# A transformer block on one core: another order of loads and splits at the start, and no border between attention and perceptron

## The chip, the cores and the metric

The kernel runs on one core of a Trainium2 chip. The metric is the device time of one execution in microseconds (us), the median over repeated runs. A profile of one execution shows when each instruction of each engine began and ended. The engines are named as the profile names them: PE (TensorE) multiplies matrices, PEld loads its weights, DVE (VectorE), ACT (ScalarE) and POOL (GpSimd) do element-wise work, SP (SyncE) issues data transfers (DMAs); SPq, ACTq and PEq are the engines' sequencers. PEclk is the TensorE clock that was granted, as a share of full speed.

## The reference, cut to what matters

```
x: (16, 256, 512) f32, mask: (16, 512), Wq, Wk, Wv: (256, 256)
per batch:  Q, K, V = W @ x            (16 heads of 16)
            att = softmax over keys of (Q K^T / 4 + b) * m + (1 - m) * -1e30
            y   = att V                -> (512, 256), transposed to (256, 512)
wq = ternary_quant(w)                  (groups of 64; w_gate_up (4096, 512), w_proj (512, 2048))
gate, up = split(y @ wq_gate_up^T)     (2048 each)
h   = silu(gate) * up;  hn = h / sqrt(mean(h * h) + eps)
out = x + hn @ wq_proj^T
```

## The kernel before, in words

Each f32 factor of a product is split into two parts of the type that TensorE multiplies in one pass: a cast copy (`xh`, `w_h`, `first_h`) and the rest (`xl`, `w_l`, `first_l`), and a product is made of two or three passes over these. The program has two blocks, `attention` and `feed_forward`; each has an instruction list for each engine, and between the blocks all engines meet.

**Start of the attention block.** SP loads x of batch 0 (`xs`), then the three weights (`w_nat`), the masks, and rows that hold constants. PE waits for all three weights and transposes them into three PSUM banks (L709 to L716). ACT casts the transposed weights (`w_h`, L495); `rest_of_w` on DVE subtracts (L586), with the mask bias (L592 to L605) worked out between its three calls. POOL splits x of batch 0 (`split_x(0)`, L420, L422). PE then projects the queries and keys of batch 0 in four halves (`project_qk`, order 0, 2, 1, 3; 0 and 1 are queries, 2 and 3 keys) and the values (`project_v`). ACT and DVE copy and split the halves; `first_rest` on DVE subtracts (L618). SP stores the parts in memory (`store_first`, L284, to `parts_d`) and loads them back in another layout (`load_side`, L293, L294; heads in pairs, four groups g), with the mask bias from memory (`load_bias`, L299). DVE fills the constant columns of `vx`. Products of batch 0 can begin when the query side, the key side and the bias of group 0 are in `qk`.

**Attention.** For each batch there are four stages of eight units. In a unit, PE multiplies two 50-row products (`max_bank`, L833), whose row maxima DVE takes (L637), and from the third stage on two 52-row products (L806) of an earlier group, whose exponentials ACT takes (L532); the eight `values` products (L843) come at every other unit. Seven PSUM banks (`ring`) go round by a plan made ahead. The maxima of a group are transposed (`turn_max`, L738), copied by ACT (`copy_max`, L525), split by POOL (L439, L441) and loaded as two more rows of `qk` (`load_max`, L323); the 52-row products wait for these. In some units PE does another piece of work (`TURNS`): projections for the next batch, transposes of the output. In batch 0, ACT issues the stores of two halves of batch 1 (`store_parts`, L246). The quantization of the perceptron's weights runs beside the attention.

**The end of the attention block and the perceptron.** PE finishes the last `values`, waits for the copy `av_s` (L537) and makes sixteen transposes (`turn_y`, L742) into four banks; DVE divides (`y_tile`, L646, L648), and SP stores the last y. Then the second block begins: for each pair of batches sixteen tiles f of gate and up products (L1166), `project` of the tile before (L1152), Silu on ACT (L1024), h on DVE (L1080), its split on ACT and DVE (L1030, L1084), a sum of squares on POOL. In the first pair, the transposed weights beyond the first nine tiles are still cast (L1106, L975, `cast_proj` L1040).

Of the kernel before, what the change touches and what calls it, by code (L numbers as in the profile page):

```python
# [19 lines left out]
F32 = mybir.dt.float32  # L20
# [6 lines left out]
P = 128  # L27
# [27 lines left out]
CHUNKS = 3  # L55
WG = T // QUANT
# [38 lines left out]

Shared = namedtuple("Shared", "wgu wp gu_n p_n yf yh yl gate_in up_in proj_in gate_cast up_cast y_in y_lead y_split y_out")
# [13 lines left out]
def attention(nc, at, shared, x, mask, wq, wk, wv, b, w_gate_up, w_proj, parts_d, bias_d, y_d, wgu_d, wp_d):  # L110
    with ExitStack() as ctx:  # L111
        gu_n, p_n, wgu, yf, yh, yl = shared.gu_n, shared.p_n, shared.wgu, shared.yf, shared.yh, shared.yl
        gate_in, up_in, proj_in, gate_cast, up_cast = shared.gate_in, shared.up_in, shared.proj_in, shared.gate_cast, shared.up_cast
        y_in, y_lead, y_split, y_out = shared.y_in, shared.y_lead, shared.y_split, shared.y_out
        def sb(name, shape, dt=F32):
            return ctx.enter_context(nc.sbuf_tensor(name, shape, dt))

        def sem(name):
            return ctx.enter_context(nc.semaphore(name))

        ident = sb("ident", [P, P])
        w_h = at("w_h", [P, 3, CT, C], F32R, 152)
        w_l = at("w_l", [P, 3, CT, C], F32R, 160)
        mask_all = at("mask_all", [NB, T], F32, 158)
        b_col = sb("b_col", [NB, 1])
        bias_f = at("bias_f", [NB, 2, T], F32, 0)
        bias_p = at("bias_p", [NB, 2, T], F32R, 4)
        xs = at("xs", [P, CT, T], F32, 128)
        xh = at("xh", [P, CT, T], F32R, 132)
        xl = at("xl", [P, CT, T], F32R, 136)  # L130
        mask_b = at("mask_b", [P, 2, T], F32, 140)
        qk_f = at("qk_f", [P, 2, T], F32, 8)
        parts = at("parts", [P, 2, 2, T], F32R, 144)

        qk = (at("qk_even", [P, 2, HP, T], F32R, 96), at("qk_odd", [P, 2, HP, T], F32R, 168))
        shift_row = at("shift_row", [2, T], F32, 166)
        vx = at("vx", [P, 2, TT, NH, 2 * DH], F32, 68)
        neg_max = sb("neg_max", [P, 2, GH * TT])
        max_f = sb("max_f", [GH * TT, P])
        max_p = sb("max_p", [GH * TT, 2, P], F32R)  # L140
# [1105 lines left out]
```

## Time and profile before

| | |
|---|---|
| three runs | 1609.28, 1611.53, 1614.15 us, median 1611.53 |
| profiled execution | 1609.68 us, of which the span is 1607.8 |
| busy in the span | PE 97%, DVE 62%, ACT 59%, POOL 42% |
| mean granted clock of TensorE | 0.989 |

The span runs from the first to the last instruction; the profiled execution is 1.9 us longer, and all places in the trace are counted from the span's start. A busy TensorE is not one at its peak, since the ends of its pipelined products are modelled.

### The profile page before, as it was taken

The numbers are of one execution on the slowest core, as the hardware profiler recorded it, in microseconds if no ns is written. First come the engines' busy times: TensorE is split into PE (matmuls) and PEld (weight loads), VectorE is DVE, ScalarE is ACT, GpSimd is POOL, SyncE is SP. The second block draws the span as 40 slices with busy tenths as digits, with TensorE's granted clock in tenths as the row PEclk, the third lists the DMA queues.
The fourth block names the chain that finished last, engine by engine and source line by source line (L and its number), as shares of the span: only waits on it lengthen the run. The fifth ranks groups of instructions, "written<-read, shape, count | busy, mean of one in ns | idle before, by whom it ended". The sixth has DMA issues, their size and how long they took to land. (4 is left out here: it accounts for less than half of the span.)

```text
span 1607.8 us, 24697 instructions
## 1 busy us (share of the span) xinstructions
PE 1562.0 (97%) x8332; PEld 971.4 (60%) x8332; DVE 1002.2 (62%) x1709; ACT 947.0 (59%) x1858; POOL 672.4 (42%) x696
## 2 busy tenths in 40 slices
PE   5899999999999999999999899999999999999998
PEld 4444444444444444444443688888888888888886
DVE  5888898899888988898899522323232322222242
ACT  2587778777877787778788543333333433333332
POOL 2544654465446544554435332424232332323222
PEclk8799999999999999999999999999999999999999
DMA  6555544564456445645475200201010010201010
GB/s 187 154 152 156 164 134 138 156 175 131 139 149 176 135 139 148 179 127 145 126 183 126 77 27 27 79 1 54 26 52 26 27 51 0 78 0 52 0 53 27
DMA packets 126872, 159.79 MB, mean 99 GB/s; under 512 B 39312, under 2 KB 64656, under 8 KB 126768
## 3 DMA queue, kind: packets, MB, share of 16 engines
q1 hardware_dynamic: 126224, 157.44, 34.9%
q8 instruction: 54, 0.88, 0.2%
q10 hardware_dynamic: 544, 1.05, 0.2%
q14 instruction: 50, 0.41, 0.1%
HBM read 94.14 MB, written 56.69 MB: 94 GB/s over the span
## 5 line engine op out<-in xcount | busy, mean ns | idle before, releaser
L637 DVE TENSOR_REDUCE neg_max<-ring 128x1 f32<-128x512 f32 x1024 | 648.1, 684 | 88.1 <-PE ring L833 88.0
L532 ACT ACTIVATE probs<-ring 128x512 f32<-128x512 f32 x1024 | 558.0, 597 | 160.6 <-PE ring L806 155.7
L982 POOL TENSOR_TENSOR ssq<-ssq,sq 128x512 f32<-128x512 f32 x119 | 166.6, 1400 | 443.2 <-ACT sq L1032 443.2
L1080 DVE TENSOR_TENSOR h<-up_ps,silu 128x512 f32<-128x512 f32 x128 | 88.6, 692 | 404.1 <-PE up_ps L1166 326.0
L843 PE MATMUL av_ps<-probs,vx 128*32 128x512 f32 x2048 | 274.5, 608 | 2.3 <-ACT probs L532 2.3
L1030 ACT ACTIVATE hh<-h 128x512 fp32r<-128x512 f32 x128 | 81.0, 633 | 249.5 <-DVE h L1080 249.5
L833 PE MATMUL ring<-qk_even 50*128 50x512 f32 x512 | 198.2, 475 | 13.2 <-DMA qk_even<-parts_d 10.6
L833 PE MATMUL ring<-qk_odd 50*128 50x512 f32 x512 | 199.2, 457 | 3.7 <-DVE neg_max L637 0.9
L1166 PE MATMUL gate_ps<-yh,wgu 128*128 128x512 f32 x512 | 199.3, 389 | 2.3 <-PEq L111 2.3
L1166 PE MATMUL gate_ps<-yl,wgu 128*128 128x512 f32 x512 | 199.2, 389 | 0.0
L1166 PE MATMUL up_ps<-yh,wgu 128*128 128x512 f32 x512 | 199.2, 389 | 0.0
L1166 PE MATMUL up_ps<-yl,wgu 128*128 128x512 f32 x512 | 199.2, 389 | 0.0
L1152 PE MATMUL out_ps<-wp,hh 128*128 128x512 f32 x508 | 198.4, 391 | 0.0
L1152 PE MATMUL out_ps<-wp,hl 128*128 128x512 f32 x508 | 197.7, 389 | 0.0
L806 PE MATMUL ring<-qk_even 52*128 52x512 f32 x512 | 186.0, 456 | 7.0 <-DMA qk_even<-max_p 5.0
L1024 ACT ACTIVATE silu<-gate_ps 128x512 f32<-128x512 f32 x128 | 76.7, 599 | 190.9 <-PE gate_ps L1166 190.9
L806 PE MATMUL ring<-qk_odd 52*128 52x512 f32 x512 | 181.2, 450 | 3.2 <-DVE neg_max L637 1.4
L833 PEld LDWEIGHTS ring<-qk_even 50*128 50x128 f32 x512 | 85.1, 192 | 142.6 <-ACT probs L532 97.9
L833 PEld LDWEIGHTS ring<-qk_odd 50*128 50x128 f32 x512 | 85.0, 184 | 136.3 <-ACT probs L532 104.1
L1084 DVE TENSOR_TENSOR hl<-h,hh 128x512 fp32r<-128x512 f32 x128 | 88.7, 693 | 88.0 <-ACT hh L1030 88.0
L432 POOL CAST parts<-qk_f 128x512 fp32r<-128x512 f32 x60 | 36.6, 610 | 226.8 <-DVE qk_f L611 131.3
L1166 PEld LDWEIGHTS gate_ps<-yh,wgu 128*128 128x128 f32 x512 | 96.1, 188 | 22.5 <-issue 2.5
(104 smaller groups left out, 2220.2 us busy)
## 6 DMA issues: line engine op xcount, KB each, us to landing
parts_d<-parts SPq DMA_DIRECT2D x116, 256.0 KB
qk_even<-parts_d SPq DMA_DIRECT2D x128, 128.0 KB
qk_odd<-parts_d SPq DMA_DIRECT2D x128, 128.0 KB
xs<-in_x_dram SPq DMA_DIRECT2D x16, 512.0 KB, 3.8
wf<-in_L_ffn_w_gate_up_dram SPq DMA_DIRECT2D x32, 256.0 KB, 2.8
qk_even<-parts_d SPq DMA_DIRECT2D x128, 64.0 KB
qk_odd<-parts_d SPq DMA_DIRECT2D x128, 64.0 KB
y_d<-y_s SPq DMA_DIRECT2D x16, 512.0 KB, 3.9
```

Of the source, the lines that this page charges most:

```text
L532: act.activation(probs[:, k, 2 * half + odd, :], bank[:, :], ACT.Exp).then_inc(exp_done, 1)
L637: dve.tensor_reduce(out=neg_max[:, par, c:c + 1], in_=bank[:, :], axis=AX.X, op=ALU.max, negate=True).then_inc(max_done, 1)
L806: pe.matmul(ring[BANK[batch, ("sc", unit, odd)]][:, :], qk[gpar][rows, 1, pair, P * k:P * k + P], qk[gpar][rows, 0, pair, :], start=True, ...
L833: pe.matmul(ring[BANK[batch, what]][:, :], qk[par][rows, 0, pair, P * q:P * q + P], qk[par][rows, 1, pair, :], start=True, stop=True).then ...
L843: last = pe.matmul(av_ps[32 * h:32 * h + 32, :], vx[:, par, k, GH * g + h, :], probs[:, k, h, :], start=(k == 0), stop=(k == TT - 1), tile ...
L982: pool.tensor_tensor(ssq[:, par, :], ssq[:, par, :], sq[:, f % 2, :], ALU.add).then_inc(ssq_done, 1)
L1024: act.activation(silu[:, f % 2, :], gate_ps[f % 2][:, :], ACT.Silu).then_inc(silu_done, 1)
L1030: act.activation(hh[:, f % 2, :], h[:, f % 2, :], ACT.Copy).then_inc(hh_done, 1)
L1080: dve.tensor_tensor(h[:, f % 2, :], up_ps[f % 2][:, :], silu[:, f % 2, :], ALU.mult).then_inc(h_done, 1)
L1084: dve.tensor_tensor(hl[:, f % 2, :], h[:, f % 2, :], hh[:, f % 2, :], ALU.subtract).then_inc(hl_done, 1)
L1152: last = pe.matmul(out_ps[i][:, :], part[:, f % 2, P * i:P * i + P], wp[:, f, :], start=(f == 0 and part is hh), stop=(f == FT - 1 and par ...
L1166: last = pe.matmul(bank[f % 2][:, :], wgu[:, f, side, k, :], part[par][:, k, :], start=(k == 0 and part is yh), stop=(k == KT - 1 and part ...
```

## The change

It does these things.
- SP loads Wq first, then x, then Wk and Wv; each weight has its own semaphore, and PE transposes each when it has landed.
- x of batch 0 is split by ACT and DVE and no longer by POOL. DVE's order is: x, `rest_of_w(0)`, `rest_of_w(1)`, the mask bias, then the key halves, with `rest_of_w(2)` behind the copy of the first.
- POOL fills `vx` and subtracts the query halves.
- `load_bias` and `load_max` may be issued by any queue: ACT issues `load_bias` of group 0 behind half 2, and `load_max(0, 0, 0)` in unit 11 of batch 0. SP loads group 1's two sides before it stores halves 1 and 3.
- Behind the value projection PE makes twenty products whose result nobody reads.
- The two blocks become one. The perceptron's banks are the same eight that the attention uses. The last sixteen transposes come behind the first tile's gate and up products, the last four y tiles behind the first tile on DVE, and the first `project` waits for these. SP no longer waits for the last y's store before it loads the y of the next pair. Casts that overwrite memory still in use wait for its readers (`probs_free`, `sums_free`).

Cut to its core, at one indentation for lines that only moved in or out:

```
+KEEP_WARM = 20
...
@@ attention, sync
-    sp.dma_start(xs[:, :, :], x[0].rearrange("(k p) t -> p k t", p=P)).then_inc(x_in, 16)
     for i, w in enumerate((wq, wk, wv)):
-        sp.dma_start(w_nat[:, i, :, :], w.rearrange("(k p) c -> p k c", p=P)).then_inc(weights_in, 16)
+        sp.dma_start(w_nat[:, i, :, :], w.rearrange("(k p) c -> p k c", p=P)).then_inc(weights_in[i], 16)
+        if i == 0:
+            sp.dma_start(xs[:, :, :], x[0].rearrange("(k p) t -> p k t", p=P)).then_inc(x_in, 16)
...
-    store_first(0, 1)
-    store_first(2, 2)
-    sp.wait_ge(bias_stored, 16)
-    load_bias(0, 0, 0)
+    store_first(0)
+    store_first(2)
     sp.wait_ge(first_out[0], 32)
     load_side(0, 0, 0)
     sp.wait_ge(first_out[2], 32)
     load_side(0, 1, 0)
-    store_first(1, 3)
-    store_first(3, 4)
-    load_bias(0, 0, 1)
     load_side(0, 0, 1)
     load_side(0, 1, 1)
-    load_bias(0, 0, 2)
-    load_bias(0, 0, 3)
+    store_first(1)
+    store_first(3)
+    for g in (1, 2, 3):
+        load_bias(sp, 0, 0, g)
...
-        if first:
-            load_max(0, 0, 0)
...
@@ attention, gpsimd
-    split_x(0)
+    pool.memset(vx[:, :, :, :, DH:2 * DH], 0.0).then_inc(v_fill, 1)
+    pool.wait_ge(v_fill, 1)
+    pool.memset(vx[:, :, :, :, DH:DH + 1], 1.0).then_inc(v_fill, 1)
+    for i in range(2):
+        pool.wait_ge(first_lead, 2 * i + 1)
+        pool.wait_ge(first_copied, i + 1)
+        pool.tensor_tensor(first_l[i], first_f[i], first_h[i], ALU.subtract).then_inc(first_split[i], 1)
...
@@ attention, scalar
+    act.wait_ge(x_in, 16)
+    for k in range(CT):
+        act.activation(xh[:, k, :], xs[:, k, :], ACT.Copy).then_inc(x_lead, 1)
...
+        if i == 2:
+            act.wait_ge(bias_stored, 16)
+            load_bias(act, 0, 0, 0)
...
+                if batch == 0 and unit - 2 in turns and turns[unit - 2] == ("max", 0):
+                    load_max(act, 0, 0, 0)
...
@@ attention, vector
+    for k in range(CT):
+        dve.wait_ge(x_lead, k + 1)
+        dve.tensor_tensor(xl[:, k, :], xs[:, k, :], xh[:, k, :], ALU.subtract).then_inc(x_split, 1)
     rest_of_w(0)
+    rest_of_w(1)
     dve.wait_ge(const_in, 32)
...
-    rest_of_w(1)
...
-    rest_of_w(2)
...
     for n, i in ((1, 2), (3, 3)):
...
-        first_rest(n - 1, i - 2)
-        first_rest(n, i)
-    dve.memset(vx[:, :, :, :, DH:2 * DH], 0.0).then_inc(v_fill, 1)
-    dve.wait_ge(v_fill, 1)
-    dve.memset(vx[:, :, :, :, DH:DH + 1], 1.0).then_inc(v_fill, 1)
+        if i == 2:
+            rest_of_w(2)
+        dve.wait_ge(first_lead, n + 1)
+        dve.tensor_tensor(first_l[i], first_f[i], first_h[i], ALU.subtract).then_inc(first_split[i], 1)
...
@@ attention, tensor
-    pe.wait_ge(weights_in, 48)
     for i in range(3):
+        pe.wait_ge(weights_in[i], 16)
...
     project_v(1, ring[5])
+    for _ in range(KEEP_WARM):
+        pe.matmul(av_ps[:, :], w_h[:, 0, 0, 0:P], w_h[:, 1, :, :].rearrange("p k o -> p (k o)"), start=True, stop=True)
...
-    wait(pe, max_copied, 4 * NB)
-    wait(pe, av_copied, 4 * NB)
-    for i in range(TT):
-        turn_y(i, ring[i])
+
+def last_turns(pe):
+    pe.wait_ge(max_copied, 4 * NB)
+    pe.wait_ge(av_copied, 4 * NB)
+    for i in range(TT):
+        for g in range(NG):
+            last = pe.transpose(ring[i][:, P * g:P * g + P], av_s[:, g, P * i:P * i + P], ident[:, :])
+        last.then_inc(y_turned, 1)
...
+def last_done(eng):
+    eng.wait_ge(y_done, TT * NB)
...
@@ feed_forward, sync
     sp.wait_ge(y_split, KT)
-    sp.wait_ge(y_out, 16 * NB)
     load_y(sp, y_d, shared, 1)
...
@@ feed_forward, vector
             tile(n, f, inverse_of_last=(f == 1 and not first))
+            if first and f == 0:
+                for i in range(TT):
+                    last_y.tile(dve, i)
...
@@ feed_forward, tensor
         if first:
             pe.wait_ge(proj_cast, f + 1)
+            if f == 0:
+                last_y.done(pe)
...
                 last.then_inc(ready, 1)
+            if first and f == 0:
+                last_y.turns(pe)
```

`last_y.tile` is `y_tile` of before for the last batch; `last_y.turns` and `last_y.done` are the two functions above.

## Rows read from the trace of the kernel before

**Rows 1.** Page, part 1: busy time and share of the span, PE's instructions.

```profile
PE 1562.0 (97%) x8332; PEld 971.4 (60%) x8332; DVE 1002.2 (62%) x1709; ACT 947.0 (59%) x1858; POOL 672.4 (42%) x696
```

**Rows 2.** Stretch table: length, busy us by engine, PEclk, DMA share, GB/s.

```profile
82.00:136.00 54.00, 53.38 (x334) 23.79 (x328) 48.85 (x88) 43.04 (x89) 28.70 (x33) 1.00 0.57 155
```

**Rows 3.** Chain that ended last: start, length, engine, line; eight products.

```profile
1034.61 1.81 PE up_ps L1166 x8
```

**Rows 4.** PE's waits: who ended them, us in total, times, longest.

```profile
PE ring L833 <- DMA qk_even<-parts_d: 10.6, 3, 8.9
...
PE ring L806 <- DMA qk_even<-max_p: 5.0, 2, 4.6
...
PE gate_ps L1166 <- PEq L111: 2.3, 1, 2.3
```

**Rows 5.** Timeline to 30 us: start, length, engine, line, operation, idle before.

```profile
4.65 0.61 POOL L420 CAST xh<-xs 128x512 fp32r<-128x512 f32 x1 [3.16 <-DMA xs<-in_x_dram]
...
7.17 2.79 PE L714 MATMUL ring<-ident,probs 128*128 128x128 f32 x12 [7.17 <-DMA probs<-in_L_cond_Wv_dram]
...
8.93 0.69 DVE L586 TENSOR_TENSOR w_l<-ring,w_h 128x512 fp32r<-128x512 f32 x1 [7.52 <-ACT w_h L495]
...
9.67 0.79 PE L723 MATMUL ring<-xh,w_h 128*128 128x512 f32 x1
...
13.77 0.34 SPq L327 DMA_DIRECT2D bias_d<-bias_p  x1
...
15.27 3.34 SPq L284 DMA_DIRECT2D parts_d<-probs  x4
...
18.65 2.77 SPq L299 DMA_DIRECT2D qk_even<-bias_d  x2
...
24.11 0.30 SPq L293 DMA_DIRECT2D qk_even<-parts_d  x1
...
28.39 2.34 PE L833 MATMUL ring<-qk_even 50*128 50x512 f32 x8 [8.89 <-DMA qk_even<-parts_d]
```

**Rows 6.** Page, part 5: an ACT cast of 128x512; busy, mean ns.

```profile
L1030 ACT ACTIVATE hh<-h 128x512 fp32r<-128x512 f32 x128 | 81.0, 633 | 249.5 <-DVE h L1080 249.5
```

**Rows 7.** DMA issues to 30 us: count, KB, us from issue to landing.

```profile
bias_d<-bias_p SPq DMA_DIRECT2D x1, 64.0 KB, 4.9
```

**Rows 8.** Stretch table, two stretches of four us; PEclk third from the end.

```profile
20.00:24.00 4.00, 0.00 (x0) 0.00 (x0) 1.06 (x2) 1.72 (x5) 3.33 (x4) 0.74 0.65 210
...
60.00:64.00 4.00, 4.00 (x17) 1.55 (x16) 2.32 (x5) 2.21 (x5) 2.65 (x3) 0.50 0.12 32
```

**Rows 9.** Stretch table, batch 0 from the first reduce; DVE is third.

```profile
52.52:69.22 16.70, 15.15 (x64) 7.55 (x64) 10.61 (x19) 10.02 (x20) 10.21 (x11) 0.59 0.44 139
29.19:69.22 40.03, 33.51 (x120) 17.80 (x118) 33.29 (x59) 14.08 (x28) 16.60 (x19) 0.66 0.61 168
69.22:80.44 11.22, 11.04 (x75) 5.01 (x75) 10.12 (x19) 9.10 (x20) 8.08 (x10) 1.00 0.47 134
```

**Rows 10.** Timeline, 36 to 69 us: the maxima of group 0, unit 24.

```profile
36.78 4.78 ACTq L246 DMA_DIRECT2D parts_d<-parts  x4
...
42.29 0.45 POOL L441 TENSOR_TENSOR max_p<-max_f,max_p 16x128 fp32r<-16x128 f32 x1
...
47.87 2.78 SPq L323 DMA_DIRECT2D qk_even<-max_p  x4
...
53.90 0.79 PE L806 MATMUL ring<-qk_even 52*128 52x512 f32 x2 [4.59 <-DMA qk_even<-max_p]
...
68.69 0.49 PE L833 MATMUL ring<-qk_even 50*128 50x512 f32 x1
```

**Rows 11.** Timeline at the border, 891 to 898 us.

```profile
891.26 1.07 PE L843 MATMUL av_ps<-probs,vx 128*32 128x512 f32 x8 [0.70 <-ACT probs L532]
...
893.14 1.94 PE L742 MATMUL ring<-ident,av_s 128*128 128x128 f32 x16 [0.81 <-ACT av_s L537]
...
895.96 0.42 DVE L648 TENSOR_TENSOR y_s<-ring,rsum 128x256 f32<-128x256 f32 x1
...
897.41 0.47 PE L1166 MATMUL gate_ps<-yh,wgu 128*128 128x512 f32 x1 [2.33 <-PEq L111]
```

More of the change, by code:

```diff
@@ L93 @@
 BANK, BEFORE = place_banks()
+Parts = namedtuple("Parts", "sync gpsimd scalar vector tensor")
+LastY = namedtuple("LastY", "probs_free sums_free turns tile done")
 Shared = namedtuple("Shared", "wgu wp gu_n p_n yf yh yl gate_in up_in proj_in gate_cast up_cast y_in y_lead y_split y_out")
@@ new lines, in feed_forward @@
+    silu_done = sem("silu_done")
+    h_done = sem("h_done")
+    hh_done = sem("hh_done")
+    hl_done = sem("hl_done")
+    sq_done = sem("sq_done")
+    ssq_done = sem("ssq_done")
+    ssq_summed = sem("ssq_summed")
+    ones_done = sem("ones_done")
+    inv_step = sem("inv_step")
+    inv_done = sem("inv_done")
+    proj_used = sem("proj_used")
+    raw_done = sem("raw_done")
+    res_done = sem("res_done")
+    res_out = sem("res_out")
+    proj_cast = sem("proj_cast")
+    last_used = sem("last_used")
@@ new lines, in feed_forward, with sync_part, load_x, store @@
+    last_raw = sem("last_raw")
+    last_done = [sem(f"last_done{i}") for i in range(4)]
+    sp_passed = sem("mlp_sp_passed")
+    pool_passed = sem("mlp_pool_passed")
+    def sync_part(sp):
+        def load_x(n):
+            sp.dma_start(xt[:, :, :], x.rearrange("(n a) (k p) d -> n p (a k) d", a=2, p=P)[n]).then_inc(x_in, 16)
+        def store(n):
+            wait(sp, res_done, 4 * n + 8, sp_passed)
+            sp.dma_start(out.rearrange("(n a) (k p) d -> n p (a k) d", a=2, p=P)[n], res[:, :, :]).then_inc(res_out, 16)
+        sp.wait_ge(y_split, KT)
+        load_y(sp, y_d, shared, 1)
+        sp.wait_ge(gate_cast, FT)
+        sp.wait_ge(up_cast, FT)
+        load_x(0)
+        with sp.Fori(0, PAIRS - 2) as n:
+            wait(sp, y_split, KT * (n + 2), sp_passed)
+            load_y(sp, y_d, shared, n + 2)
+            store(n)
+            load_x(n + 1)
+        store(PAIRS - 2)
+        load_x(PAIRS - 1)
+        for i in (1, 2, 3, 0):
+            sp.wait_ge(last_done[i], 1)
+            sp.dma_start(out.rearrange("(n a) (k p) d -> n p (a k) d", a=2, p=P)[PAIRS - 1, :, i, :], res[:, i, :]).then_inc(res_out, 16)
+        sp.wait_ge(res_out, 16 * PAIRS + 48)
@@ L1192, in adaln_ffn @@
+    return Parts(sync_part, gpsimd_part, scalar_part, vector_part, tensor_part)
 def adaln_ffn(nc, x, mask, wq, wk, wv, b, w_gate_up, w_proj, out):
```

1790 lines of the change are left out of this document (884 added, 906 removed).

## The prediction

> **What bounds the kernel now.** I read the page's first part, then the busy time by stretches, then TensorE's waits, then the two ends in the timeline. The first shows one engine near its limit: TensorE busy for 97% of the span [rows 1]. The stretch table says how to use that: in a 54 us piece of the attention stage (about one batch) TensorE works 53.38 us at full granted clock, while VectorE works 48.85 [rows 2]. In the perceptron stage eight products take 1.81 us end to end [rows 3]. Nothing in this change touches those middles. So what an end of the kernel gives up moves everything behind it, and the time can only come from the few places where TensorE stands still. The wait list names them: 10.6 us for the first query and key rows, 4.6 of the 5.0 us for `max_p`, both in batch 0, and 2.3 us at the border between the two blocks [rows 4].
>
> **Term A, the first rows.** Now x is loaded first and the transposes wait for all three weights (7.17). The first projection starts at 9.67 [rows 5], and the first 50-row product at 28.39, after 8.89 us idle [rows 5]. Between them lies one chain: projection, split, store to `parts_d`, load back. SP's store issue ends at 15.27 + 3.34 = 18.61; the load of the second side starts at 24.11, when that store has landed (5.5 us later); the product follows 4.28 us after that [rows 5].
>
> The change starts the transposes of each weight on its own. x, the second load, should land when the first two loads (the same bytes) do, an estimate of 5.4 us: x alone was there at 4.65, all four at 7.17 [rows 5]. Two x casts on ACT (0.63 each, an ACT cast of this shape [rows 6]), then x's second subtraction and `rest_of_w(0)` on VectorE (0.69 each [rows 5]) put the first projection at about 5.4 + 1.3 + 1.4 = 8.1 us, 1.5 us earlier. The bounds are 0 (x lands with the last weight) and 2.5 (9.67 - 7.17: nothing but that wait is left out). Behind it `rest_of_w(1)` comes directly after `rest_of_w(0)`, ahead of the bias work, so the second projection no longer waits for it; the subtraction of half 0 goes from VectorE to POOL, out of the way of half 2's (0.69 saved); `rest_of_w(2)` steps in front of half 2's subtraction (0.69 lost). I take 1.7 us for the whole chain, between 0 and 3.
>
> What is moved past whom: `load_bias` for group 0 leaves SP, where two issues took 2.77 us [rows 5], for ACT. That is worth nothing on the path, because SP stood waiting at 24.11 for a landing anyway. On ACT it is a wait in front of other work: the bias store is issued at about 12 us instead of 13.77 and lands 4.9 us later [rows 5, 7], so ACT is held until 17, issues for 2.8, then does half 1's two copies, half 3's cast (0.63 each) and the four v copies, whose price I put at most at a full cast each: done by 24.3. TensorE needs the v copies before the first rows, at 26.7. Cover: 2.4 us; past that each us of ACT is a us of A. Halves 1 and 3 are stored later than their splits need, but behind group 1's loads on SP, and group 2 is not read before 47 us. The memsets of vx on POOL are not in the trace; 2176 columns at a cast's 0.61 per 512 [rows 5] are 2.6 us, ended long before POOL's first subtraction.
>
> **The twenty products.** At 1.81 / 8 = 0.227 us [rows 3] they take 4.5 us, at the half clock 9.1. The projections ended at 28.39 - 8.89 = 19.5 [rows 5]; moved up they end near 17.8, and the twenty at 22.3, or 26.9 at half clock: hidden under the wait for the rows, at worst 0.2 us of it. What they give is the clock: TensorE did nothing after 19.5, and the granted clock, 0.74 of full speed as a mean over 20 to 24 us, shows that it fell inside that stretch [rows 8]. From 22.3 to 26.7 TensorE again idles 4.4 us, so I expect the rows to meet the lower level (1.2 GHz) once more, and the products to be worth 0. Upper bound: VectorE's pauses behind slow projections, part of term B.
> The Trainium skill, "TensorE: Matmul & The Clock Gate", Part 1, says that the slow clock is the default and activity releases it. By that rule the products keep the rows at 2.4 GHz if nothing idle follows them, and the row at 20 to 24 us agrees that idling lets it fall. Either way the sum changes by less than a microsecond, since VectorE paces those units.
>
> **Term B, batch 0 up to unit 24.** From its first reduce at 29.19 to the first of unit 24 at 69.22, VectorE works 33.29 of 40.03 us: 6.74 idle, nearly all after 52 [rows 9]. The cause is `load_max(0,0,0)`: `max_p` is ready at 42.74, but SP, in its order, first issues all the `load_side` of groups 2 and 3, and starts on it at 47.87; 2.78 us of issue and 3.25 of flight later, at 53.90, the first 52-row product runs, after 4.59 us of waiting [rows 10]. And then the clock is at half (0.50 in 60 to 64 us [rows 8]), because TensorE had just stood still.
> In the new order ACT issues these four DMAs itself at unit 11. ACT had been blocked by two stores up to 41.56 [rows 10]; moved up with the rest by 1.7 and followed by `copy_max` and one cast, `max_p` is ready near 41.0, issued until 43.8 and landed by 47.1. TensorE reaches unit 16 at about 47: the wait goes, or nearly. Behind ACT's issue stand three weight casts and the first exponentials, which come only after unit 16's products, so nothing is late through it.
> Next limit: VectorE, which now has 33.29 us of work in a row. Later it idles 1.10 of 11.22 us (69.22 to 80.44 [rows 9]); the same tenth of the 10.6 us of work behind unit 16 leaves 1.1 idle. So B = 6.74 - 1.1 = 5.6 us. Lower bound 1.0 (the 4.6 us wait stays), upper 6.7. The clock hardly matters: if it stays at half, units 16 to 23 take the 14.8 us they took from 53.90 on, and from 47.2 that ends at 62.0; VectorE's bound is 69.22 - 1.7 - 5.6 = 61.9.
>
> **Term C, the border.** Now: last eight value products at 891.26 (1.07), wait for the copy, sixteen transposes from 893.14 (1.94), y tiles until 896.38, block end and start, first gate product at 897.41 [rows 11]. Without the border the gate products follow at about 892.3, 5.1 us earlier; the y split and the weight casts it needs were long done. The transposes come back between the first and the second tile: 1.94. C = 5.1 - 1.9 = 3.2 us.
> Cover for the new waits: `project(0, 0)` now needs the last y tiles too. Ahead of it come the gate and up products of two tiles (2 x 1.81 us each [rows 3]) and the transposes: 892.3 + 3.6 + 1.9 + 3.6 = 901.4. VectorE: h at 896.2 when up is done, `hh` and `hl` until 898.3 (0.69, 0.63, 0.69 [rows 5, 6]), then the four y tiles, at most 3.24 us (893.14 to 896.38 [rows 11]): 901.5. Just in time. If VectorE is later by a us, C loses that us; ACT's Silu, behind a copy and a cast, is the one to watch. I keep C between 1.5 and 4.2 (the transposes' price halved). SP's y load for pair 1 waits behind the store of the last y, as before, and is read forty us later: 0.
>
> **Sum.** 1.7 + 5.6 + 3.2 = 10.5 us. The profiled execution took 1609.68 us (span 1607.8 and 1.9 around it): 1599.2. It lies 1.85 below the median of the three runs, from which the same sum gives 1601.0. I say 1600.
>
> **The rivals.**
> 1. *Rows no earlier.* The chain to the first product is one of DMA landings (5.5 and 4.3 us), and other loads share the queue. For: the landing, not SP, ended the last wait. Against: the stores themselves are issued earlier. A = 0: 8.8 us gained, 1602.
> 2. *`max_p` still late.* ACT is held by its stores or the DMAs wait behind 2 MB of rows. For: ACT was blocked for 4.78 us there [rows 10]. B = 1 to 2: about 6.3 us gained, 1604.
> 3. *The start gives nothing*, because VectorE or the DMAs fill what is freed: only C is left, 3.2 us, 1607.5, within what runs can tell.
> 4. *Slower.* The lower clock lasts. Unit 16 meets a TensorE that has worked in bursts; each us at half clock in the part that TensorE bounds costs half a us. It decides when the slow stretch is longer by (10.5 + 4.8) x 2 = 31 us than now: then the kernel ends near 1615. Against: full clock was back in the very next stretch of [rows 2], and at half clock TensorE has no pauses, so activity raises it.
>
> **How the numbers follow.** About 0.3% of 1611.5, 4.8 us, can be told from no change. Chances: the forecast 0.53, rival 1 0.20, rival 2 0.15, rival 3 0.07, rival 4 0.03, more than all bounds 0.02. The likeliest gives 1600. The range reaches down to 1595.5 (the upper ends of A and B and 1 us of C) and up to 1605.5 (rival 2 from the median). Faster: 0.53 + 0.20 + 0.15 + 0.02 = 0.90; within: 0.07; slower: 0.03.
>
> **What would show it.** First 50-row product near 26.7 (A); the wait of the 52-row products for `max_p` under 1 us and VectorE's reduce of unit 24 near 62 (B); first gate product 5.1 us after the last value products' place of now, sixteen transposes behind it and no wait ahead of the first out product (C); the stretches between unchanged. Wrong it would be if ACT's early wait held the v copies past the rows, or if `project(0, 0)` stood waiting for y tiles.

## The result, and the profile after

Twelve runs of each kernel gave a median of 1609.72 us (1604.12 to 1613.19) against 1613.08 us (1609.08 to 1618.35): a ratio of 0.9973, interval 0.9961 to 0.9986. The change gains 0.27%, some 4 us, inside the 0.3% that counts as no change. Forecast were 10.5 us. The profiled execution took 1608.41 us (span 1606.6) against 1609.68 us (span 1607.8): 1.3 us.

The new beginning and the new border did what they were meant to. The first rows reach TensorE at 27.16 us instead of 28.39 [rows 5], and the 4.59 us wait for `max_p` [rows 10] is gone: the first 52-row product of unit 16 starts at 48.99 instead of 53.90. In its place stand short waits for group 2's side rows and for VectorE's `qk_f`. TensorE's timeline of the changed kernel (start, length, engine, line, operation, idle time before it):

```profile
27.16 2.34 PE L833 MATMUL bank<-qk_even 50*128 50x512 f32 x8 [5.23 <-DMA qk_even<-parts_d]
...
48.89 0.50 PE L833 MATMUL bank<-qk_even 50*128 50x512 f32 x1 [0.84 <-DMA qk_even<-parts_d]
48.99 0.63 PE L806 MATMUL bank<-qk_even 52*128 52x512 f32 x2
...
50.79 0.50 PE L806 MATMUL bank<-qk_even 52*128 52x512 f32 x1 [0.85 <-DVE qk_f L619]
```

At the border the first gate product stands 0.99 us behind the last value products instead of 6.15 [rows 11], and the first `project(0,0)` product follows without a wait. The same timeline:

```profile
893.33 1.06 PE L843 MATMUL bank<-probs,vx 128*32 128x512 f32 x8 [0.43 <-ACT probs L537]
894.32 0.50 PE L1192 MATMUL bank<-yh,wgu 128*128 128x512 f32 x1
...
898.11 1.91 PE L870 MATMUL bank<-ident,av_s 128*128 128x128 f32 x16
...
903.49 0.39 PE L1178 MATMUL bank<-wp,hh 128*128 128x512 f32 x1
```

But the last value products start 2.07 us *later* than before (893.33 against 891.26), although the first 52-row product had come 4.9 us earlier. Two places lost it. The first is batch 0. In the stretch table of the changed kernel (columns as in [rows 9]; DVE third, PEclk third from the end) VectorE hardly idles until 53.24, where it worked 25.00 of 25.28 us, but loses 4.41 of the next 12.45, at a granted clock of 0.59. The last row is a piece of that stretch, in which TensorE never pauses and VectorE does:

```profile
27.96:65.69 37.73, 33.13 (x120) 17.17 (x118) 33.04 (x58) 14.25 (x28) 17.57 (x20) 0.70 0.63 172
27.96:53.24 25.28, 21.41 (x71) 11.50 (x69) 25.00 (x46) 7.66 (x16) 8.74 (x11) 0.76 0.74 190
53.24:65.69 12.45, 11.72 (x49) 5.67 (x49) 8.04 (x14) 6.60 (x13) 8.83 (x10) 0.59 0.42 136
...
56.00:60.00 4.00, 4.00 (x16) 1.52 (x16) 2.33 (x5) 2.21 (x5) 2.52 (x3) 0.50 0.41 151
```

The second is the tail, the last thirty us of attention. There the granted clock was at full speed throughout before the change, as in this stretch of the kernel before:

```profile
864.00:868.00 4.00, 3.41 (x22) 1.27 (x20) 3.93 (x9) 3.06 (x7) 2.15 (x4) 1.00 0.15 32
```

Now it falls twice. Stretches of the changed kernel, the first of them in the middle of the stage, which is as in [rows 2]:

```profile
82.00:136.00 54.00, 53.21 (x329) 23.69 (x328) 48.40 (x88) 43.20 (x89) 28.00 (x32) 1.00 0.63 153
...
864.00:868.00 4.00, 3.36 (x16) 1.56 (x17) 3.24 (x7) 1.58 (x4) 3.76 (x4) 0.79 0.52 129
868.00:872.00 4.00, 4.00 (x18) 1.44 (x16) 2.32 (x5) 1.90 (x5) 0.67 (x1) 0.50 1.25 283
880.00:884.00 4.00, 2.26 (x16) 0.84 (x14) 0.00 (x0) 2.88 (x6) 4.00 (x5) 0.92 0.48 103
884.00:888.00 4.00, 4.00 (x20) 0.90 (x20) 0.00 (x0) 3.45 (x7) 4.00 (x9) 0.50 1.15 249
```

Ahead of the second fall TensorE stands still, and the value products behind it take 1.93 us instead of 1.07:

```profile
881.95 0.50 PE L806 MATMUL bank<-qk_odd 52*128 52x512 f32 x2 [1.74 <-DMA qk_odd<-max_p]
882.38 1.07 PE L843 MATMUL bank<-probs,vx 128*32 128x512 f32 x8
883.37 1.22 PE L806 MATMUL bank<-qk_odd 52*128 52x512 f32 x4
884.52 1.93 PE L843 MATMUL bank<-probs,vx 128*32 128x512 f32 x8
```

To see such losses apart I cut each profile at VectorE's maxima, two to a unit, and at the last value products. Columns, in us: start of the first reduce; units 0 to 15; units 16 to 23; units 24 to 55; from there the 424 units to unit 480; from unit 56 to the last value products; length of POOL's last cast of `max_p`; then the tail in two parts, from unit 480 to VectorE's last maximum and from there to the last value products. The names are those of the experiments below.

```
                    first  0-15  16-23  24-55  56-479  56-last  cast  480-max  max-last
before              29.19 21.95  18.07  51.88  705.23  770.17  0.55    47.69     17.25
before_again        29.29 22.36  15.66  53.76  705.19  770.25  0.55    47.81     17.25
before_late         29.61 21.69  17.98  51.87  705.36  771.27  0.28    48.66     17.25
border_only         29.55 22.29  15.35  52.77  705.36  775.17  2.23    49.92     19.90
border_only_late    29.73 23.67  14.24  53.32  705.33  770.98  0.28    47.83     17.83
after               27.96 21.48  16.25  52.12  705.06  775.52  1.97    49.50     20.95
after_again         29.34 22.53  15.18  57.47  705.37  774.78  2.11    49.51     19.90
warm0               28.58 21.28  15.97  53.01  704.93  776.30  2.56    50.31     21.06
border_back         29.07 21.52  16.92  51.99  705.53  773.93  1.64    49.36     19.04
sp_order            28.87 21.93  16.84  51.88  705.01  770.17  0.55    47.92     17.25
late_casts          28.72 21.42  14.20  53.81  705.35  770.57  0.28    47.98     17.25
late_casts_2        28.50 24.12  14.15  53.29  705.35  771.15  0.28    48.55     17.25
late_max3           29.39 22.26  16.20  53.17  705.37  770.36  0.28    47.74     17.25
fill                28.68 22.41  14.10  54.32  705.07  770.50  0.55    48.18     17.25
fill_late           28.62 25.88  12.66  56.46  706.14  771.57  0.28    48.19     17.25
fill16_late         28.83 23.73  12.67  55.34  705.80  772.07  0.28    49.02     17.25
fill16_late_max3    28.30 24.50  12.67  56.11  705.34  771.59  0.28    49.01     17.25
```

For the two profiled executions the sum is: 1.23 (first reduce) + 0.47 + 1.82 (units 0 to 23) - 0.24 - 5.35 (unit 56 to the last values) = -2.07, and 3.27 from there to the end of the span (716.54 us before, 713.27 after): 1.2 us, the difference of the spans.

### The profile page after: what moved, and what is told of

The parts are those of the page before. It is cut to its first block, busy times and chain, and to the rows that moved or that the text cites. A ratio compares the mean times of both kernels' runs of the same rounds, so it can differ in the third digit from the quotient of the medians.

```text
span 1606.6 us, 24727 instructions
## 1 busy us (share of the span) xinstructions
PE 1571.6 (98%) x8352; PEld 975.4 (61%) x8352; DVE 991.6 (62%) x1707; ACT 948.5 (59%) x1860; POOL 675.4 (42%) x696
## 4 chain that ended last, share of the span: by engine, by line
PE 82%; DVE 12%; SPq 3%; issue 1%; DMA 1%; POOL 0%; ACT 0%; DVEq 0%; POOLq 0%; ACTq 0%
PE bank L1192 29%; PE bank L1178 14%; PE bank L843 12%; PE bank L833 11%; DVE neg_max L638 8%; PE bank L721 6%; PE bank L806 5%; PE bank L730 3%; PE bank L740 1%; DVE wscale L659 1%; SPq L307 1%; SPq L306 1%; DVE wabs L654 1%; SPq L261 1%; DVE qk_f L619 1%
## 5 line engine op out<-in xcount | busy, mean ns | idle before, releaser
L638 DVE TENSOR_REDUCE neg_max<-bank 128x1 f32<-128x512 f32 x1024 | 647.9, 684 | 86.7 <-PE bank L833 86.7
L537 ACT ACTIVATE probs<-bank 128x512 f32<-128x512 f32 x1024 | 558.3, 593 | 160.2 <-PE bank L806 154.9
L1192 PE MATMUL bank<-yh,wgu 128*128 128x512 f32 x1024 | 398.6, 389 | 0.0
L1192 PE MATMUL bank<-yl,wgu 128*128 128x512 f32 x1024 | 398.4, 389 | 0.0
L843 PE MATMUL bank<-probs,vx 128*32 128x512 f32 x2048 | 277.6, 614 | 0.9 <-issue 0.5
L1192 PEld LDWEIGHTS bank<-yh,wgu 128*128 128x128 f32 x1024 | 192.2, 188 | 40.8 <-issue 0.8
L833 PE MATMUL bank<-qk_even 50*128 50x512 f32 x512 | 197.9, 471 | 10.6 <-DMA qk_even<-parts_d 6.1
L833 PE MATMUL bank<-qk_odd 50*128 50x512 f32 x512 | 200.6, 460 | 3.4 <-DVE neg_max L638 1.0
L1178 PE MATMUL bank<-wp,hh 128*128 128x512 f32 x508 | 198.4, 391 | 0.0
L1178 PE MATMUL bank<-wp,hl 128*128 128x512 f32 x508 | 197.7, 389 | 0.0
```

What stands on the lines that cost most here:

```text
L537: act.activation(probs[:, k, 2 * half + odd, :], bank[:, :], ACT.Exp).then_inc(exp_done, 1)
L638: dve.tensor_reduce(out=neg_max[:, par, c:c + 1], in_=bank[:, :], axis=AX.X, op=ALU.max, negate=True).then_inc(max_done, 1)
L833: pe.matmul(ring[BANK[batch, what]][:, :], qk[par][rows, 0, pair, P * q:P * q + P], qk[par][rows, 1, pair, :], start=True, stop=True).then ...
L843: last = pe.matmul(av_ps[32 * h:32 * h + 32, :], vx[:, par, k, GH * g + h, :], probs[:, k, h, :], start=(k == 0), stop=(k == TT - 1), tile ...
L1178: last = pe.matmul(out_ps[i][:, :], part[:, f % 2, P * i:P * i + P], wp[:, f, :], start=(f == 0 and part is hh), stop=(f == FT - 1 and par ...
L1192: last = pe.matmul(bank[f % 2][:, :], wgu[:, f, side, k, :], part[par][:, k, :], start=(k == 0 and part is yh), stop=(k == KT - 1 and part ...
```

## The experiments

Theory T1: the beginning and the border give what they should, but the tail gives several us back, and the half clock takes most of term B. Rivals: the tail is an accident of one execution (T2); other loads, not the clock, take term B (T3). Each ratio is to the kernel before, run beside it on the same chip, with its 95% interval.

**The changed kernel once more** (no edit).

> The changed kernel once more, nothing edited, for a second profile. Theory T1 (the tail gives the gain back): TensorE again stops about 1.7 us for the `max_p` rows near 882 us, POOL's cast of `max_p` again takes near 2 us beside VectorE's nine weight casts, and the granted clock is again at half in parts of 864 to 892; ratio to the kernel before 0.996 to 0.9985. Theory T2 (those stretches were an accident of the one profiled execution): the profile shows 864 to 892 at full clock as before the change, and a time of 1603 to 1605 us; the median of the runs still near 1609, for a reason not yet found.

Measured: median 1605.69 us, ratio 0.9966 (0.9948 to 0.9983); the profiled execution took 1614.40. The slow cast and the half clock in the tail came back, so T2 in its plain form is out, although the median of the runs is 4 us below that of the first twelve. The profile also shows a second place that varies: at unit 40 TensorE waited for `max_p` rows and the clock fell, and units 24 to 55 took 57.47 us instead of the 52.12 of the first profile. Its timeline, and its TensorE alone by stretches:

```profile
94.84 0.79 PE L806 MATMUL bank<-qk_even 52*128 52x512 f32 x2 [2.63 <-DMA qk_even<-max_p]
```

```profile
92.00:96.00 4.00, 1.37 (x5) 0.85 0.81 238
96.00:100.00 4.00, 4.00 (x18) 0.50 0.51 172
```

**The kernel before once more** (no edit).

> The kernel before once more, nothing edited, for a second profile. If the profiled 1609.68 us of the prediction was an ordinary execution (T2), the profile gives 1609 to 1611 with the tail at full clock. If it was a lucky one (T1), the profile gives 1612 to 1615 us and shows what the changed kernel's profiles show in the tail: POOL's last cast of `max_p` at 1.6 to 2.2 us instead of 0.55, and granted clock under 1 in parts of 864 to 896.

Measured: median 1613.25 us, ratio 1.0007 (0.9994 to 1.0019); profiled 1609.77, with the tail at full clock. So for the tail the profiled 1609.68 us was no exception among profiles; but the median run is 3.5 us longer than either, and no profile shows where. The two ways through batch 0 differ: 18.07 us for units 16 to 23 in one, 15.66 in the other, where the wait for `max_p` was 2.56 us instead of 4.59, and at unit 56 they stand together again (121.10 and 121.08).

**Late casts.**

```
             if f == 0:
                 dve.wait_ge(gate_in[0], 16)
                 dve.wait_ge(qk_split, 4 * NB - 4)
+                dve.wait_ge(max_split, 4 * NB)
```

> The changed kernel with one wait more on VectorE: the nine weight casts at the end of the attention stage start only when the last group's `max_p` is split. T1: POOL's cast of `max_p` goes from 1.97 us to 0.4 to 0.6, TensorE's wait for `max_p` from 1.7 to under 0.5, the half clock in 882 to 890 goes, and the kernel is 2 to 4 us faster than the changed one run beside it (ratio to before about 0.9955). The casts themselves end at 880 instead of 877, long before the first gate product. T2: within 1 us of the changed kernel.

Measured: median 1606.59 us (1603.78 to 1608.82), ratio 0.9958 (0.9944 to 0.9971). POOL's cast took 0.28 us, the wait for `max_p` is gone, the tail is at full clock. The median is no better than that of the changed kernel beside it (1605.69), so the 2 to 4 us did not show there; what went is the upper part of the spread: the longest run was 1614.40 and is 1608.82. A second set gave 1606.28 us (1604.82 to 1608.20), 0.9947 (0.9928 to 0.9966).

> The changed kernel with late casts once more, as the base of the two runs beside it: units 16 to 23 in 14 to 16.5 us, partly at half clock; ratio 0.9955 to 0.9965.

How POOL's cast is held is in the rows. In the changed kernel VectorE's nine weight casts run in one piece, and POOL's cast of `max_p` ends when they end (877.6 against 877.4). DVE and POOL in the tail of the changed kernel:

```profile
874.31 3.11 DVE L704 CAST wgu<-gu_n 128x512 fp32r<-128x512 bf16 x9
```

```profile
875.59 1.97 POOL L432 CAST max_p<-max_f 16x128 fp32r<-16x128 f32 x1 [6.92 <-ACT max_f L530]
```

In the kernel before (second profile) the fourth cast has to wait for the store of `wp_d`, and POOL's cast slips in behind the third:

```profile
876.01 1.09 DVE L703 CAST wgu<-gu_n 128x512 fp32r<-128x512 bf16 x3
879.27 10.43 DVE L703 CAST wgu<-gu_n 128x512 fp32r<-128x512 bf16 x6 [2.17 <-DMA wp_d<-wq]
```

```profile
876.70 0.55 POOL L439 CAST max_p<-max_f 16x128 fp32r<-16x128 f32 x1 [4.35 <-ACT max_f L525]
```

With late casts the order is the other way round, and now it is VectorE that is held by POOL:

```profile
874.09 0.28 POOL L432 CAST max_p<-max_f 16x128 fp32r<-16x128 f32 x1 [4.32 <-ACT max_f L530]
```

```profile
875.03 10.12 DVE L705 CAST wgu<-gu_n 128x512 fp32r<-128x512 bf16 x1 [1.54 <-POOL max_p L434]
```

The Trainium skill, "SBUF — State Buffer", "Who interferes with whom", says that a cast on VectorE can take the port pair which it shares with GpSimd, that the pair is locked and not divided, and that the order of issue decides who is blocked. The trace agrees that it is held, 1.97 us against 0.28 for the same cast, and shows the hold outlasting the VectorE cast that was running: in each of the five slow cases POOL's cast ended 0.14 or 0.15 us behind the ninth.

The table bears it out. From VectorE's last maximum to the last value products, the five profiles in which the cast took 1.64 us or more need 19.04 to 21.06 us, the other twelve 17.25 to 17.83. So the held cast costs some 2 to 4 us, the second fall of the clock included.

The loss begins earlier. In all five the clock falls a first time ahead of the cast: in the changed kernel at 864 to 868 us, where the cast starts at 875.59. VectorE's last maximum then stands 49.36 to 50.31 us behind the start of unit 480, against 47.69 to 48.19 in the eight profiles that keep the full clock there (48.55 to 49.02 in four with a shorter fall). That is another 1 to 3 us. All four with the shorter fall have late casts, so these don't prevent a fall; why the five longer ones stand only in kernels without them is open.

Whether the cast is held hangs on a race between the landing of the `wp_d` store and the end of VectorE's third weight cast. The store lands 1.8 us after it in the kernel before (878.87 against 877.04), in the changed one 1.6 us ahead of it (873.78 against 875.40). In the nine profiles without the added wait, the cast is slow in the five where the store lands first (by 0.5 to 1.8 us) and 0.55 us in the four where it lands behind (by 0.4 to 2.1 us), two of which have the new beginning and the new border (`sp_order`, `fill`). The first fall weighs on this race, as VectorE's casts follow its last maximum: counted from unit 480 they start 1.8 us later in the mean of the five than in that of the four, while the store lands 0.8 us earlier.

**The border alone** (beginning as in the kernel before, no unused products), then the same with late casts, and **the kernel before with late casts**.

```
-KEEP_WARM = 20
+KEEP_WARM = 0
...
+        sp.dma_start(xs[:, :, :], x[0].rearrange("(k p) t -> p k t", p=P)).then_inc(x_in, 16)
         for i, w in enumerate((wq, wk, wv)):
...
-        load_side(0, 0, 1)
-        load_side(0, 1, 1)
         store_first(1)
         store_first(3)
...
+            if first:
+                load_max(sp, 0, 0, 0)
...
+        split_x(0)
```

> Only the border is changed; loads, splits, stores and the load of `max_p` at the beginning are as in the kernel before, no unused products. T1: term C alone, 3.3 us between the last value products and the first out product, the tail as in the kernel before (wait for `max_p` near 0.3, full clock): ratio 0.9979, profiled 1606.5. T2 (the border is worth less in the median): ratio 0.999 to 1.000.

Measured: median 1607.31 us, ratio 0.9969 (0.9954 to 0.9983), lower than expected, although the profile met the slow cast and the half clock that were not expected there. The whole change beside it had 0.9966 (0.9948 to 0.9983): what the new beginning adds to the border can't be told in the runs.

> Only the border changed, and the late casts. With the tail steady, term C stands alone: 3.3 us less than the kernel before with late casts, ratio to the kernel before 0.996 to 0.9975. If the border's gain in the earlier run was in part luck of the tail: 0.998 or more.

Measured: median 1607.20 us, ratio 0.9959 (0.9944 to 0.9975), the longest of six runs 1607.92. From the last value products to the end of the span it is 713.26 us here and in the changed kernel 713.27, against 716.54 in the kernel before: term C is 3.3 us in every profile that has it. The ratios of the two kernels say 5.0 and 6.6 us; where the rest comes from, no profile shows.

> The kernel before with the one wait of the late casts added (VectorE's nine weight casts at the end of attention start when the last `max_p` is split). If the slow cast of `max_p` strikes the kernel before too in part of its executions, its longest runs go (none above 1615) and its median falls by 1 to 3 us: ratio 0.998 to 0.9995. If it strikes only kernels with the change (two profiles of before have 0.55 us there), the ratio is 1.000.

Measured: median 1611.33 us, ratio 0.9996 (0.9981 to 1.0010), longest run 1620.25. So the kernel before gains nothing that can be told by late casts. The border alone, with the old beginning, did meet the slow cast (2.23 us), so it is not the new beginning that calls it up. Nor is it shown that the change meets the first fall of the clock more often: it stands in one of three profiles of the kernel before (this one, where the late casts kept the cast at 0.28 us) and in eight of the fourteen others.

**The border put back** (the other calls are divided between the two blocks likewise).

```
-        block = ctx.enter_context(nc.Block())
...
+        with nc.Block() as block:
...
                 heads.tensor(pe)
+                last_y.turns(pe)
+        with nc.Block() as block:
...
                 mlp.tensor(pe)
```

> The changed kernel with the border between the two stages put back (two blocks, the sixteen transposes and y tiles ahead of the border); the new beginning stays. T1: 3.1 us are gained by the middle of the attention stage, and the tail gives 3 to 5 us back: ratio 0.999 to 1.001. If the beginning alone kept its gain to the end: 0.998. T2: 0.998.

Measured: median 1611.31 us, ratio 0.9987 (0.9971 to 1.0003). It overstates the border: from the last values to the end it takes 718.27 us, 1.7 more than the kernel before. The slow cast is there (1.64 us), and the interval holds what both theories expected.

**No unused products.**

```
-KEEP_WARM = 20
+KEEP_WARM = 0
```

> The changed kernel without the twenty unused products. T1: TensorE idles from 17.2 to 27.2, the granted clock falls before 22 instead of after 24, the first rows meet the half clock in both, and the time agrees with the changed kernel run before within 1.5 us either way (ratio to the kernel before 0.995 to 0.999). If the products are worth something, it is slower by 2 us or more (ratio above 0.999).

Measured: median 1606.91 us, ratio 0.9965 (0.9950 to 0.9980), within its expectation: the twenty products are worth nothing that can be told. Stretches of this kernel, then of the changed one:

```profile
20.00:24.00 4.00, 0.00 (x0) 0.00 (x0) 1.41 (x1) 3.00 (x8) 2.90 (x3) 0.50 0.60 209
...
28.00:32.00 4.00, 4.00 (x13) 2.82 (x14) 3.42 (x6) 0.00 (x0) 0.00 (x0) 0.50 0.79 155
```

```profile
20.00:24.00 4.00, 1.93 (x9) 1.27 (x7) 1.41 (x1) 1.55 (x5) 3.84 (x5) 1.00 0.71 210
24.00:28.00 4.00, 0.84 (x4) 0.81 (x6) 0.04 (x1) 0.00 (x0) 1.12 (x1) 0.83 0.88 194
28.00:32.00 4.00, 4.00 (x12) 2.51 (x10) 4.00 (x7) 0.00 (x0) 0.00 (x0) 0.50 0.76 164
```

The products hold the clock until TensorE idles 5.23 us behind them; the rows meet the half clock either way.

**More unused products**, to hold the clock through batch 0. The first such kernel has forty products ahead of the rows and these:

```
+            if first and st in (1, 2):
+                fill(6, GP * (st - 1))
...
+                if first and unit < 16 and unit not in turns:
+                    fill(3, GP * st)
```

> The changed kernel with forty unused products ahead of the rows instead of twenty, and 42 more in batch 0 (three in each unit below 16 without other work, six ahead of units 8 and 16), all into the bank of the value sums, which is free there. Theory T1 (term B was lost to the half clock, because VectorE paces the units below 16 and TensorE pauses): full clock from 17 to 70 us, the first reduce of unit 24 at 61.5 to 63 instead of 65.69, 2 to 4 us faster than the changed kernel: ratio to before 0.993 to 0.995. Theory T3 (term B was lost to other loads that come late, side rows and bias rows): the clock is full, but unit 24 starts at 65 or later and the time is that of the changed kernel or, by TensorE's own added 9.5 us, up to 3 us longer.

Measured: median 1610.36 us, ratio 0.9994 (0.9977 to 1.0012). The clock was full from 16 to 52 us and then fell; unit 24 at 65.20. So it missed most of the units that T1 is about. The next kernel goes further, with two a unit below 15, three in units 15 to 19, and late casts; the lines that differ:

```
+                fill(4, GP * (st - 1))
...
+                if first and unit < 20 and (unit not in turns or unit >= 15):
+                    fill(2 if unit < 15 else 3, GP * st)
```

> The changed kernel with late casts, forty unused products ahead of the rows and 49 in units 0 to 19 of batch 0, two in each unit below 15, three in units 15 to 19, four ahead of units 8 and 16. The earlier filling stopped at unit 15 and the clock fell at 53 us. T1 (the half clock at units 16 to 23 is what term B lost): full clock from 17 to 70, units 16 to 23 in 12.0 to 12.8 us instead of 14.2 to 16.3, unit 24 at 62 to 63.5, ratio 0.993 to 0.995. T3 (VectorE and late loads pace it all): units 16 to 23 still take 14 us, unit 24 at 65, ratio 0.996.

Measured: median 1611.26 us, ratio 0.9985 (0.9971 to 0.9999). The clock fell near 39 us, and units 0 to 15, with extra products at half clock among them, took 4.4 us longer than in the changed kernel (with late casts alone -0.1 and 2.6 us); but units 16 to 23, now at full clock, took 12.66.

**Products in units 15 to 19 alone**, nineteen of them, with late casts; twenty ahead of the rows.

```
+            if first and st == 2:
+                fill(4, GP * (st - 1))
...
+                if first and 15 <= unit < 20:
+                    fill(3, GP * st)
```

> The changed kernel with late casts and nineteen unused products only where the clock falls: four ahead of unit 16 and three in each of units 15 to 19. T1 (term B was lost to the half clock in units 16 to 23): the clock stays full from 48 to 70, units 16 to 23 take 12.5 to 13 us (12.66 with full clock in the earlier filled kernel) instead of 14 to 16.3, unit 24 starts 1.5 to 3.5 us earlier than in the base, ratio 0.993 to 0.995. T3 (VectorE and late loads set the pace there): no change against the base, or up to 2 us longer through the added products.

Measured: median 1609.06 us, ratio 0.9972 (0.9954 to 0.9991), against 0.9947 (0.9928 to 0.9966) for its base on the same chip: not the gain that T1 promised, and if anything slower. Its stretches from 52 us on are at full clock; the second fence has the base:

```profile
52.00:56.00 4.00, 3.78 (x22) 2.44 (x20) 3.43 (x8) 2.73 (x6) 2.00 (x3) 1.00 0.68 239
56.00:60.00 4.00, 4.00 (x24) 2.09 (x25) 4.00 (x7) 3.95 (x8) 3.76 (x5) 1.00 0.41 115
60.00:64.00 4.00, 3.91 (x27) 1.94 (x26) 3.78 (x8) 3.59 (x7) 2.34 (x3) 1.00 0.17 52
```

```profile
56.00:60.00 4.00, 3.55 (x16) 1.46 (x15) 4.00 (x7) 3.41 (x7) 3.76 (x5) 0.50 0.53 200
60.00:64.00 4.00, 4.00 (x26) 1.57 (x18) 2.33 (x5) 2.21 (x6) 1.78 (x2) 0.67 0.33 115
```

Units 16 to 23 take 12.67 us instead of 14.15, as T1 said; as unit 16 starts at the same point in both (52.57 and 52.62), the 1.5 us are the clock's. But units 24 to 55 take 55.34 instead of 53.29, and the sum is the same (68.0 against 67.4). The gain is given back at unit 32, where TensorE now waits for the next `max_p` rows, and behind that wait the clock falls again (0.73 in 80 to 84 us):

```profile
78.59 0.67 PE L814 MATMUL bank<-qk_even 52*128 52x512 f32 x2 [1.62 <-DMA qk_even<-max_p]
```

Those rows come from SP, and SP issues them on its own timetable. Its queue in this kernel, in the changed one and in the second profile of the kernel before, the loads of `max_p` for units 32 and 40:

```profile
74.67 2.75 SPq L261 DMA_DIRECT2D qk_even<-max_p  x4
...
89.82 2.66 SPq L261 DMA_DIRECT2D qk_even<-max_p  x4
```

```profile
72.77 2.74 SPq L261 DMA_DIRECT2D qk_even<-max_p  x4
...
86.99 2.66 SPq L261 DMA_DIRECT2D qk_even<-max_p  x4
```

```profile
75.39 2.74 SPq L323 DMA_DIRECT2D qk_even<-max_p  x4
...
89.61 2.66 SPq L323 DMA_DIRECT2D qk_even<-max_p  x4
```

So T1 holds for units 16 to 23, and behind them a wait for loads, T3's cause, takes the gain in this profile.

**SP's order mended.**

```
+        store_first(1)
+        store_first(3)
         load_side(0, 0, 1)
         load_side(0, 1, 1)
-        store_first(1)
-        store_first(3)
-        for g in (1, 2, 3):
+        for g in (2, 3):
             load_bias(sp, 0, 0, g)
...
                 load_bias(act, 0, 0, 0)
+                load_bias(act, 0, 0, 1)
```

> The changed kernel with SP's order mended: the stores of halves 1 and 3 go ahead of the loads of group 1's sides, as in the kernel before, and ACT loads group 1's bias rows behind group 0's. SP then starts on the sides of groups 2 and 3 near 33 instead of 36.6 us. T3: the waits for bias rows ahead of unit 8 (1.0 to 2.5 us) and for side rows ahead of unit 16 (0.8 to 2.4) go, unit 24 starts 2 us earlier, ratio 0.994 to 0.9955. T1: the waits go, but the half clock from 54 to 64 stays, unit 24 starts within 1 us of 65.7 and the time is that of the changed kernel.

Measured: median 1609.07 us, ratio 0.9976 (0.9964 to 0.9989). SP started the sides of groups 2 and 3 0.4 us earlier (36.20 instead of 36.59) and ended at the same point (48.2 against 47.9): issues that take 0.43 us apiece took up to 1.35. The order of SP's issues was not the limit there. The waits at units 8 (2.76 us, now for side rows) and 17 (1.29) stayed.

**`max_p` for unit 40 on ACT**, with late casts; the expectations call this unit 32.

```
-            if not first:
+            if not first and batch > 1:
                 load_max(sp, group - 1, 1 - par, NG - 1)
...
+                if batch == 1 and unit - 2 in turns and turns[unit - 2] == ("max", -1):
+                    load_max(act, 3, 0, NG - 1)
```

> The changed kernel with late casts, and ACT instead of SP loads the `max_p` rows of batch 0's last group (used at unit 32). SP reaches that load only behind all of batch 1's loads (87 to 89 us), and TensorE waited there 0.9 to 2.6 us in five of nine profiles, once with 6.7 us lost in all. Theory: that wait goes, no run above 1608, ratio 0.9945 to 0.9955. Rival: ACT's four issues (2.7 to 3.6 us) hold exponentials back by as much, ratio 0.996 as with late casts alone.

Measured: median 1606.60 us, ratio 0.9956 (0.9940 to 0.9972): as late casts alone. The wait for the rows is gone in the profile, but TensorE is no more busy there: 3.11 of 4 us in 88 to 92, behind `probs` and `qk_f` of ACT. This fits the rival, and so it is not shown that SP's load is the limit at unit 40. With this edit and the products of units 15 to 19 together:

> The kernel of the run beside it, and ACT also loads the `max_p` rows for unit 32. If the three edits add up: the wait at 91 to 95 us is gone, ratio 0.992 to 0.9945, the fastest of all kernels. If the wait at 91 to 95 only hides TensorE's lead over VectorE: as the run beside it within 1 us.

Measured: median 1608.16 us, ratio 0.9967 (0.9954 to 0.9981). The edits don't add up. No kernel is clearly ahead of the changed one; late casts alone keep its median and narrow its spread (5.0 us instead of 11.5 beside it).

## Why the prediction was wrong, point by point

**The sum in the two profiled executions.** Forecast were 10.5 us. Term A gave 1.23, term B 2.05 up to unit 56, the middle 0.17 and term C 3.27, and the tail took 5.52 back: 1.2 in all. Two steps failed: term B, and the sentence that what an end gives up moves everything behind it.

**Term A** (1.7 us, bounds 0 to 3): the first rows came 1.23 us earlier in the profiled execution. The first projection starts at 8.12 us, as forecast, and SP's first store issue ends at 16.01 instead of 18.61; half of these 2.6 us was lost again on the way through memory. Over seven profiles with the new beginning and no filling (the changed kernel twice, late casts twice, `warm0`, `border_back`, `late_max3`) the first reduce stands at 28.79 us in the mean, over five with the old one at 29.47: 0.7 us. The mechanism held; the size was too large, and the landing of the rows, which varies, decides.

**Twenty products worth 0**: held (`warm0`).

**Term B** (5.6 us): ACT's part held, it issued the `max_p` rows from 40.23 us and the wait is gone. But the reduce of unit 24 came at 65.69 us and not near 62, and VectorE idled 4.69 us of the 37.73 up to there, not 1.1. Three of its sentences failed.
- *"The clock hardly matters."* The forecast took the longer of two bounds, VectorE's work and 14.8 us for units 16 to 23 at half clock. They came one behind the other: up to 53 us VectorE paces everything, as forecast, and therefore TensorE pauses; then the clock is at half (1.2 GHz) and TensorE becomes the bound itself. In 56 to 60 us it works 4.00 of 4 us at 0.50, VectorE 2.33. From the first 52-row product to unit 24 it took 16.2 us, and the start was at 48.99 instead of 47, behind a wait for side rows. Units 16 to 23 take 12.66 us at full clock in three kernels, 14.15 at the same start without it, and 16.25 in the changed one. With 12.66 there it would have reached unit 24 at 62.1; this is an estimate, as those three started unit 16 at 52.6 to 54.5 and no kernel reached unit 24 before 64.3.
- *"Next limit: VectorE."* In the first profile nothing more was lost behind unit 24 (52.12 us for units 24 to 55, 51.88 before). In the four that reached unit 24 earliest (64.3 to 65.5 us) these units take 53.8 to 56.1, and TensorE waits 1.6 to 2.4 us in all there for `max_p` rows of units 32 and 40. SP issues these only behind batch 1's loads; its timetable moved by 2.8 us at most, about the length of the four issues that went to ACT (2.78 us [rows 10]). That SP is the limit there is argued, not shown: without its load for unit 40 nothing was gained, and the one for unit 32 was not moved.
- *The starting point.* The 4.59 us wait was that of one execution; 4.06, 2.56, 2.36 and 1.65 us were seen in four other profiles with the old beginning. The price was read from the longest.

At unit 56 the seven new profiles stand at 119.5 us in the median (117.8 to 124.5), the five old ones at 121.1. So A and B together gave 1.6 us, 0.9 by the means, and not 7.3.

**Term C** (3.2 us): 3.3 in each of the profiles that have it. No wait ahead of `project(0,0)`; the last y tile ended at 902.96, half a us ahead of it. "Just in time" was right.

**"What an end of the kernel gives up moves everything behind it."** True of the middle (704.9 to 705.5 us for 424 units in every kernel without filling of unit 16 on), false of the tail, which took 5.5 us back in the profiled execution. Where the clock falls ahead of the last maxima and POOL's cast is then held, unit 56 to the last values needs 773.9 to 776.3 us, else 770.2 to 772.1. This was in no rival. As the kernel before was seen with that fall too, it is not shown that the change brings it on.

**The rivals.** The observed gain, 4 us, is nearest to rival 3 (only C is left). Part of its reason held: where unit 24 came early, waits for DMAs filled what was freed, at units 32 and 40; the half clock and the tail it did not name. That the median of the runs came out near it is in part luck, as the tail varies by more than the new beginning gave. Rival 4's mechanism, a lower clock that lasts, struck units 16 to 23 and the tail; it did not last long enough to decide.

What stays open: why the clock falls some 43 us behind the start of unit 480 in some executions and not in others, whether the change makes that more frequent, and what the median run of the kernel before loses that none of its three profiles shows (1609.68, 1609.77 and, with late casts, 1610.85 us).

## What to carry to other kernels

Take the size of a wait from more than one profile of the same kernel before pricing its removal: here it was 4.59 us in one and 2.56 in the next, with the same time in the end. Behind a removed wait, ask not only which engine is next, but at which clock TensorE will be after the pauses that this engine forces, and when the next DMAs are due in a queue that issues in its own order. And where two engines' casts meet near a critical one, let a wait fix their order, as it kept the cast at 0.28 us in all eight profiles here, rather than leave it to a landing.

## What the runs showed of the hardware

- POOL's cast of 16x128 took 0.28 us alone, 0.55 behind the third of VectorE's casts, and 1.64 to 2.56 beside nine in a row, where it ended 0.14 or 0.15 us behind the ninth: POOL got no turn between the instructions.
- Unused products hold the granted clock, but cost time where they run at half clock themselves: with seven of them ahead of unit 16, at 0.50 to 0.57 in 44 to 52 us, units 8 to 15 took 13.7 us instead of 11.5 and 11.9 with late casts alone.
- The same pauses drop the clock in one profile and not in another. In the tail, TensorE worked 3.30 and 3.41 of 4 us in 860 to 868 in the kernel before, at full clock; 3.36 of 4 in 864 to 868 went with a fall to half clock in the changed one.
